# A fused decoder layer: where the second batch's cross-attention maxima and the first batch's exponentials stand in the two middle bodies

### What is the reference?

```
x = x + self_attention(layernorm(x))          # 16 heads of 16, rotary, causal window of 64
x = x + cross_attention(layernorm(x), ctx)    # 16 heads of 8, tokens paired to 4 x (2 batches of 256 positions)
x = x + experts(layernorm(x))                 # 8 experts, top 2 by sigmoid score, and 1 shared expert

# cross attention, for each of the batches
dot  = einsum('bhdt,bhds->bhts', q, k) / sqrt(8)        # 16 heads, 256 x 256
amap = softmax(mask * dot - (1 - mask) * 1e6, axis=-1) * mask
out  = einsum('bhts,bhds->bhdt', amap, v)

# experts
h = silu(rin @ w1[e].T) * (rin @ w3[e].T);  out += gate * (h @ w2[e].T)
```

### What was edited?

In the middle bodies all eight maximum steps of the second batch now stand in the experts' slots `k` = 1 to 8, in one pair of banks (before: four of them, in slots 4 to 7). The first four exponentials of the first batch stand in slots 5 to 8, in another pair of banks. `JOBS` keeps four exponentials, the values, the turn of the second batch's maxima and, in the second middle body, two maximum steps of the last pair. The waits follow the new order. The first and the last pair keep theirs.

```diff
-JOBS = (("exp", 0, 0), ("max", 4, 1), ("exp", 1, 2), ("max", 5, 0), ("exp", 2, 1), ("max", 6, 2), ("exp", 3, 0),
-        ("max", 7, 1), ("exp", 4, 1), ("exp", 5, 0), ("exp", 6, 1), ("exp", 7, 0))
+JOBS = (("exp", 4), ("values", 0), ("exp", 5), ("values", 1), ("turn", 1), ("exp", 6), ("half", 0), ("early", 0),
+        ("exp", 7), ("half", 1), ("early", 1), ("values", 3))
...
-                elif a == 0 or u < 5:
-                    pe.wait_ge(max2_done, 16 * i + U * a + u - 1 + (a and u == 4))
-                if a == 1 and u > 4 and 0 < i < PAIRS - 1:
-                    pe.wait_ge(exp2, 16 * i + u - 4)
+                elif a == 0:
+                    pe.wait_ge(max2_done, 16 * i + u - 1)
+                else:
+                    pe.wait_ge(max2_done, 16 * i + U + u)
...
                 elif u == 0:
-                    pe.wait_ge(max2_done, 16 * i + 11)
-                elif u < 5 and u != 1:
-                    pe.wait_ge(max2_done, 16 * i + (13, 14, 16)[u - 2])
-                elif u > 4:
+                    pe.wait_ge(max2_done, 16 * i + U)
+                elif u < 4:
+                    pe.wait_ge(exp2, 16 * i + u)
+                elif u == 4:
+                    pe.wait_ge(max2_done, 16 * i + 2 * U)
+                else:
                     pe.wait_ge(exp2, 16 * i + u - 1)
...
-                    if 3 < k < 8:
-                        cross_max_scores(i, 1, k - 4, k % 2)
+                    if 0 < k < 9:
+                        cross_max_scores(i, 1, k - 1, 0)
+                    if 4 < k < 9:
+                        cross_exp_scores(i, 0, k - 5, 1)
                     if has_experts and k > 0:
                         expert_down(f, k - 1)
-                for n, (kind, u, pair) in enumerate(JOBS):
-                    if (kind, u) == ("exp", 1):
+                for kind, u in JOBS:
+                    if kind == "exp":
+                        cross_exp_scores(i, 0, u, u % 2)
+                    elif kind == "values":
+                        for t in range(2):
+                            cross_values(i, 0, u, t)
+                    elif kind == "half":
+                        cross_values(i, 0, 2, u)
+                    elif kind == "turn":
                         if has_self:
                             pe.wait_ge(qk2_done[0], j + 1)
                         if has_experts:
                             pe.wait_ge(x3_ready, i)
-                    if kind == "exp":
-                        cross_exp_scores(i, 0, u, pair)
-                        if u >= 2:
-                            cross_values(i, 0, (u - 2) // 2, u % 2)
-                    else:
-                        cross_max_scores(i, 1, u, pair)
-                    if (kind, u) == ("exp", 5):
                         cross_turn_max(i, 1)
-                    if kind == "exp" and u > 5 and not has_next:
-                        cross_max_scores(j, 0, u - 6, 2)
-                for t in range(2):
-                    cross_values(i, 0, 3, t)
+                    elif not has_next:
+                        cross_max_scores(j, 0, u, 2)
                 second_batch(i, has_self, has_next)
...
+                    if k > 4:
+                        exponential(i, 0, k - 5, 1)
-                for kind, u, pair in JOBS:
+                for kind, u in JOBS:
                     if kind == "exp":
-                        exponential(i, 0, u, pair)
-                    if (kind, u) == ("exp", 5):
+                        exponential(i, 0, u, u % 2)
+                    elif kind == "turn":
                         turn_max(i, 1)
...
-                    if 3 < k < 8:
-                        cross_max(i, 1, k - 4, k % 2)
+                    if k > 0:
+                        cross_max(i, 1, k - 1, 0)
+                cross_max_parts(i, 1)
                 if has_experts:
                     experts_finish(f)
-                for kind, u, pair in JOBS:
-                    if kind == "max":
-                        cross_max(i, 1, u, pair)
-                cross_max_parts(i, 1)
                 second_batch(i, has_self, has_next)
```

### What does the profiler show before the change?

How to read it: one execution, slowest core, us unless ns; L and a number is a source line. 1 busy time by engine, 2 the same in 40 slices (tenths; PEclk the granted TensorE clock), 3 DMA queues, 4 the chain that set the end, 5 groups by cost and what they waited for, 6 DMA issues and landing times.

```text
span 364.4 us, 6878 instructions
## 1 busy us (share of the span) xinstructions
PE 307.5 (84%) x2586; PEld 201.5 (55%) x2606; DVE 243.4 (67%) x525; ACT 148.0 (41%) x247; POOL 104.7 (29%) x132
## 2 busy tenths in 40 slices
PE   1956887788678988989979789999789889998996
PEld 1744554654333455768624336786234667756995
DVE  5666837569765558868764756668766886453675
ACT  2031471244536543522276433212576344455221
POOL 5474340431512032345400300345002212221332
PEclk9998999999968999999999969999999999999999
DMA  8175843473447100284500000442200002000000
GB/s 234 33 170 168 206 102 58 116 291 88 121 131 212 51 5 0 60 210 129 155 34 4 3 0 2 142 122 56 62 4 0 4 3 58 20 0 16 3 15 16
DMA packets 31485, 28.29 MB, mean 78 GB/s; under 512 B 5948, under 2 KB 29212, under 8 KB 31324
## 3 DMA queue, kind: packets, MB, share of 16 engines
q1 hardware_dynamic: 28902, 26.83, 26.4%
q10 hardware_dynamic: 2550, 1.02, 1.2%
HBM read 13.63 MB, written 1.33 MB: 41 GB/s over the span
## 4 chain that ended last, share of the span: by engine, by line
PE 61%; DVE 17%; ACT 8%; DMA 5%; issue 5%; POOL 2%; SPq 2%; DVEq 0%; POOLq 0%; ACTq 0%
PE ps L1014 15%; PE ps L1055 8%; PE ps L929 8%; DVE max L1922 6%; PE ps L907 4%; PE ps L670 4%; ACT prob L1379 4%; PE ps L864 4%; PE ps L755 2%; PE ps L742 2%; PE ps L714 2%; PE ps L789 2%; DMA stack_q<-mT 2%; PE ps L738 2%; PE ps L710 1%
## 5 line engine op out<-in xcount | busy, mean ns | idle before, releaser
L1922 DVE TENSOR_REDUCE max<-ps 128x4 f32<-128x1024 f32 x64 | 77.3, 1219 | 20.9 <-PE ps L864 20.8
L1379 ACT ACTIVATE prob<-ps 128x1024 f32<-128x1024 f32 x64 | 64.4, 1026 | 40.1 <-PE ps L907 39.6
L1014 PE MATMUL ps<-xn1T,w_sb 128*128 128x128 f32 (+1 forms) x432 | 72.9, 312 | 2.8 <-DVE u L1988 2.2
L1014 PEld LDWEIGHTS ps<-xn1T,w_sb 128*128 128x128 f32 x432 | 63.6, 191 | 10.7 <-DVE u L1988 4.0
L1650 POOL TENSOR_TENSOR u_times_u<-u 128x128 f32<-128x128 f32 (+1 forms) x54 | 31.2, 580 | 86.5 <-DVE u L1988 59.5
L1055 PE MATMUL ps<-w_sb,hT 128*128 128x256 f32 x144 | 42.2, 400 | 2.0 <-DVE hT L1997 2.0
L929 PE MATMUL ps<-prob,v 128*32 128x256 f32 x512 | 39.7, 401 | 2.1 <-ACT prob L1379 1.8
L1415 ACT ACTIVATE tanh_u<-u 128x128 f32<-128x128 f32 (+1 forms) x54 | 18.4, 344 | 45.1 <-DVE u L1988 42.3
L1851 DVE TENSOR_REDUCE max<-ps 128x4 f32<-128x512 f32 x32 | 21.4, 686 | 18.2 <-PE ps L714 17.9
L1352 ACT ACTIVATE prob<-ps 128x512 f32<-128x512 f32 x32 | 19.0, 598 | 33.4 <-PE ps L742 33.4
L1988 DVE TENSOR_TENSOR u<-ps,g_bc 128x256 f32<-128x256 f32 (+1 forms) x48 | 24.4, 508 | 12.0 <-PE ps L1014 6.0
(11 more groups left out here) (157 smaller groups left out, 442.5 us busy)
## 6 DMA issues: line engine op xcount, KB each, us to landing
stack_q<-parts SPq DMA_DIRECT2D x18, 128.0 KB, 2.4
stack_1q<-parts SPq DMA_DIRECT2D x18, 128.0 KB, 2.6
stack_1k<-parts SPq DMA_DIRECT2D x18, 128.0 KB, 2.4
g_bc<-d_gates SPq DMA_DIRECT2D x8, 256.0 KB, 5.3
stack_k<-parts SPq DMA_DIRECT2D x15, 128.0 KB, 2.5
stack_0k<-parts SPq DMA_DIRECT2D x12, 128.0 KB, 2.9
stack_0q<-parts SPq DMA_DIRECT2D x12, 128.0 KB, 2.5
w_sb<-in_w SPq DMA_DIRECT2D x1, 1536.0 KB, 7.3
```

The costliest lines, as they stand in the source:

```text
L1014: mm = pe.matmul(to[:, w, :], w13_sb[:, e, k, w, :], xn3T[:, k, cols], start=(k == 0), stop=(k == KT - 1))
L1379: act.activation(prob[:, 2 * (u % 4):2 * (u % 4) + 2, :], ps[:, bank:bank + 2, :], ACT.Exp).then_inc(exp2, 1)
L1922: v.tensor_reduce(max2[:, a].rearrange("p t (j u) -> p j t u", j=2)[:, :, :, u], ps[:, bank:bank + 2, :].rearrange("p j (t s) -> p j t s", ...
```

### How long did it take before?

| | before |
|---|---|
| time, median of 3 | 364.78 us |
| the profiled execution's own time | 366.02 us |
| its span | 364.4 us |
| TensorE matmul busy | 307.5 us (84%) |
| VectorE busy | 243.4 us (67%) |
| ScalarE busy | 148.0 us (41%) |
| GpSimd busy | 104.7 us (29%) |
| mean of one cross maximum reduction (VectorE) | 1.22 us |
| mean of one cross exponential (ScalarE) | 1.03 us |
| TensorE's granted clock, 206 to 218 us | 0.72 |
| share of the ending chain on TensorE | 61% |
| share on VectorE | 17% |
| share on ScalarE | 8% |

### Did it help?

New time over old: 0.9867, so faster.

The kernel with the change took 362.69 us (median of 4 runs, 361.49 to 363.47); the kernel before, with one more run beside it, 366.64 us (median of 4, 364.67 to 369.71). The ratio is 0.9867, with a 95% interval of 0.9823 to 0.991: faster by 1.3%. The profiled execution took 363.47 us, its span is 361.8 us.

The account below looks back on a forecast made before the run. TensorE was taken to bound the changed stretch: slots grow 2.7 us, the part behind loses 3.9 us, net 1.2 us a body; with 2 us in the second, together 3.2 us less: 361.6 us, range 358.5 to 365.2 us.

Parts of the forecast that it names:

- The step on what bounds the stretch behind the slots: Behind the experts' slots: TensorE bounds; 6.5 us of its work and about 1 us of wait remain, 7.5 us against 11.4 us.
- The step on what the slots pay: Experts' slots: eight moved groups at about 0.53 us make 4.2 us; waits of 0.7 and 0.8 us fill, so 2.7 us growth.
- The step on VectorE and ScalarE having room in the slots: Experts' slots: four more reductions of 1.22 us on VectorE and four exponentials of 1.03 us on ScalarE fit.
- The other side: Experts' slots: VectorE's reads and hidden products come late, each slot drags 0.5 us more, bodies lose 2 to 3 us; 367 us.
- The step on the second middle body's extra gain: Second middle body: the last pair's first two maxima no longer queue behind the moved maxima, so it may gain 2 us.
- The step on the granted clock: A shift of when TensorE's granted clock falls (0.72 behind the first middle body's slots) adds to the spread; no size given.

### Why the time was as predicted, and the cause was not

The prediction was 361.6 us, in a range of 358.5 to 365.2 us, 3.2 us less than before; the kernel took 362.69 us against 366.64 us, 3.95 us less and a ratio of 0.9867. The size and the direction held. The reason given was only partly right, and two errors in it cancelled.

**Main cause.** Behind the experts' nine slots of each middle body two chains ran beside each other and stood in each other's way: ScalarE's eight exponentials, and VectorE's four maxima with the turn, copy and DMA of their row. The change takes four steps out of each, and the stretch falls from 11.41 to 6.94 us in the first middle body and from 11.91 to 7.12 us in the second, while the slots grow by 2.34 and 2.35 us. The full gain needs both. With the maxima alone moved, ScalarE ran its eight exponentials back to back and the stretch still took 9.90 us; the slots paid 1.91 us for the maxima, and the body was 0.40 us longer than before (kernel: 0.9986 of before, no difference beyond the noise). With the exponentials alone moved, in the better of two orders, VectorE ran its four maxima back to back and the stretch again took 9.90 us (kernel: 0.9949). With both it took 6.94 us. Up to the second batch's first exponential scores the two bodies gained 4.6 us with both, 2.3 us with the exponentials alone, and lost 0.8 us with the maxima alone: the parts add up to 1.5 us, and the other 3.1 us come only with both. Of the 4.47 us that the stretch lost in the first body, about 1.5 us came with either move alone, and the next 3.0 us only with both. Before, the two chains also waited for each other: ScalarE stood idle 1.60 us for scores that had to wait for a maximum. With the exponentials alone moved TensorE's own order reached the turn within 0.1 us of VectorE's maxima, so VectorE's row is shown to need about 9.9 us there, but not to be the only thing that does.

**The step on what bounds the stretch behind the slots: wrong.** The prediction counted what TensorE had left there, 6.5 us and a wait of 1 us, and read the 11.41 us before as 8.79 us of TensorE and its waits. TensorE's share was no limit: with the maxima alone moved it was busy 7.48 of 9.90 us, and removing 1.3 us of matmuls and 1.3 us of waits shortened the stretch by 1.5 us and not by 2.6 us. By the sum that the prediction used, each half of the change would have brought a part of the gain, and the maxima alone brought a loss. The forecast of 7.5 us came near the 6.94 us because it named the wait that is left: TensorE was busy 5.84 us (6.5 us forecast, with values groups of 1.2 us that took 1.00 to 1.07 us on the chain or 1.28 us in two halves) and waited 1.1 us for exponentials (1 us forecast). What the sum couldn't give is why no more waiting was left. After the change the chain is 0.32 us of scores, 1.00 us of values and 0.34 us of scores on TensorE, then 4.06 us of four exponentials and a copy on ScalarE, then 1.07 us of values, with 0.1 us between them. With either group left behind the slots that would not have been so, and in that the number was luck.

**The step on what the slots pay: total near, both parts wrong.** Eight groups at 0.53 us, 4.2 us, less 1.5 us of waits filled, made 2.7 us; measured 2.34 us. In the first middle body TensorE's busy time in the slots rose from 21.76 to 24.44 us, 2.7 us and not 4.2 us, and its idle time fell from 1.52 to 1.18 us, 0.3 us and not 1.5 us: the two errors cancelled. The price is not the same for the two kinds. Four maxima cost 1.91 us, 0.48 us each, nearly all of it TensorE's own time (23.70 us busy). Four exponential groups, side by side with a maximum group, added 0.43 us to that, 0.11 us each. TensorE's chain shows 0.54 us for such a pair of groups and 0.33 us for one, 0.21 us more, and the longer projection behind (1.06 us against 0.86 us) is paid once; its busy time rose by 0.74 us, and the rest of that fell into waits. Moved behind the projection, the same four groups made the slots 1.63 us longer, 0.75 us of it TensorE's own time and the rest waits, with a tanh that came later on the chain, and the kernel took 0.9975 of the time before (0.9933 to 1.0017) where the change as it is took 0.9867. Of the two waits that were to be filled, the first, 0.7 us for a gated read by VectorE, is there after as before, as that read waits for the gates' DMA; the other, 0.8 us for the last hidden product, became 0.4 us for a maximum.

**The step on VectorE and ScalarE having room in the slots: right, though tight for VectorE.** VectorE is busy 23.84 of 25.62 us in the first middle body's slots, ScalarE 9.14 us. TensorE waits 0.4 us for a maximum there. The other side, slots that drag because VectorE's reads come late, didn't happen.

**The step on the second middle body's extra gain: right in sign, small.** The forecast was 2 us against 1.2 us in the first; it gained 2.4 us against 2.1 us. No run separates the last pair's first two maxima, to which the prediction put the difference.

**The step on the granted clock: right as a source of spread.** The first gated read of the first middle body came between 157.4 and 161.7 us in seven profiled executions, whose code up to the body is the same; in two executions of the changed kernel it came at 161.7 and 157.9 us, at a mean granted clock of 0.90 and 0.93 from 80 to 130 us. That is as large as the gain. Before and after, it came 3.0 us apart (158.7 and 161.7 us); the clock is the same 0.90 from 80 to 130 us in both, but 0.96 and 0.87 in the first 40 us. These 3.0 us, less about 1.0 us that equal code between the bodies took less, are why the spans (364.4 and 361.8 us) show 2.6 us of the bodies' 4.6 us. How much of the difference the clock makes isn't shown.

That the order on TensorE matters beside the amount was seen with the exponentials alone: with the last maximum's scores behind groups that wait for ScalarE the stretch took 11.17 us and the kernel 1.0029 of the time before (0.9997 to 1.0061), with the maxima ahead (and one exponential's scores in another pair of banks) 9.90 us and 0.9949, with the same work. The Trainium skill, "PSUM — Partial Sum Buffer", section "Engine vs sequencer instructions", says that the matmuls start and complete in program order, and this case's traces agree: 1.27 us for the same work in another order.

### What carries over to other kernels?

When two engines each have a chain in the same stretch, cutting one brings little beyond the end of their waits for each other: find how long each takes with the other out of the way (here 9.90 us in both cases) before counting what a moved group takes off the busiest engine. Before counting a wait as filled by moved work, look at what ends it: the 0.7 us wait here hung on a DMA and stayed. Compare stretches between the same marks in two traces, not totals, when code far ahead of the change varies by as much as the gain. Short groups of another kind between long matmuls were cheapest side by side here, as the longer projection behind them is then paid once.

### What did the runs show of the hardware that was not expected?

Two groups of four short bf16 matmuls that stand together ahead of an f32 projection took 0.54 us of the chain, one 0.33 us, and the projection behind took 1.06 us in both cases against 0.86 us behind another f32 group. The short groups differ from the projection in type and in having operands of 64 partitions and not 128, and no run tells which of the two makes the difference. In the kernel with only the exponentials moved, in the order that took 11.17 us, the granted clock fell where TensorE had little to do. From 191.0 to 194.0 us it was busy 1.18 of 3.00 us at a clock of 1.00; then the clock's mean was 0.84 from 194.0 to 194.5 us and 0.50, the lower of its two levels, from 194.5 to 195.0 us, while TensorE was busy:

```profile
191.00:194.00 3.00, 1.18 (x14) 0.38 (x14) 1.10 (x5) 1.72 (x3) 0.00 (x0) 1.00 0.00 0
...
194.50:195.00 0.50, 0.50 (x8) 0.22 (x4) 0.00 (x0) 0.00 (x0) 0.00 (x0) 0.50 0.06 15
...
195.80:199.32 3.52, 3.52 (x31) 1.59 (x35) 1.38 (x2) 2.93 (x4) 0.00 (x0) 0.72 0.00 0
```

The last values group took 1.68 us there instead of 1.07 us, and two groups of scores behind it 0.61 and 0.52 us instead of 0.33 us. In the changed kernel the clock stayed at 1.00 in this part of both bodies. That the waits before brought the fall is argued from their order in time; no run shows it.
